# Decoder layer on one core: the transposes of the second half of the memory probabilities ahead of the next segment's second scores

### Which function is being tuned?

```python
q, k, v = map(seg, (q, k, v))                 # segments of 128 tokens, 16 heads of 64
k = jnp.concatenate([pmk, k], axis=2)         # 16 memory keys ahead of the 128
v = jnp.concatenate([pmv, v], axis=2)
scores = jnp.einsum('bhid,bhjd->bhij', q, k) * scale
...
scores = jnp.where(mask, scores, -1e+30)
attn = jax.nn.softmax(scores, axis=-1)
out = jnp.einsum('bhij,bhjd->bhid', attn, v)
out = out.transpose(0, 2, 1, 3).reshape(b * w, SEG, HEADS * DIM_HEAD)
out = out @ w_out.T
```

### Which lines change?

Two neighbouring entries of the order list change places: `M1` now stands ahead of `s1`. Since every engine walks the same list, TensorE's transposes of the memory probabilities and ScalarE's copy of them both come ahead of the scores `s1` and their exponentials. The number of entries is the same, so everything inserted by index keeps its index; where an insert falls between the two entries, what stands on each side of it changes. In the first segment of a tile `load` stands in front, and the square `ss` inserted at index 9 had `M1` behind it and now has `s1` behind it.

```diff
-ORDER = "g0 T2 s0 p0 n0 p1 T3 s1 M1 p2 r0 n1 A0 s2 t0 r1 p3 Y0 n2 t1 m0 s3 r2 p4 Y1 x0 n3 p5 x1 r3".split()
+ORDER = "g0 T2 s0 p0 n0 p1 T3 M1 s1 p2 r0 n1 A0 s2 t0 r1 p3 Y0 n2 t1 m0 s3 r2 p4 Y1 x0 n3 p5 x1 r3".split()
```

### What does the profiler show before the change?

How to read it: one execution, slowest core, us unless ns; L and a number is a source line. 1 busy time by engine, 2 the same in 40 slices (tenths; PEclk the granted TensorE clock), 3 DMA queues, 4 the chain that set the end, 5 groups by cost and what they waited for, 6 DMA issues and landing times. The chain is left out here.

```text
span 1656.8 us, 30152 instructions
## 1 busy us (share of the span) xinstructions
PE 1417.0 (86%) x10360; PEld 1006.9 (61%) x10360; DVE 916.3 (55%) x2391; ACT 835.6 (50%) x2367; POOL 612.3 (37%) x631
## 2 busy tenths in 40 slices
PE   3889988799998879979897899898778899999975
PEld 1556566567656656756565576566346577767643
DVE  5554564664656466466646565653343544566465
ACT  4546555555655555555445556455234444444422
POOL 1444443344444334433434444342342051221070
PEclk9999999899999989999999899898889999999988
DMA  6080101000110100011001001000841353344241
GB/s 193 2 275 20 38 20 49 33 21 19 64 38 20 50 32 21 20 64 39 13 26 63 19 21 47 19 11 27 304 178 48 105 198 100 115 145 137 90 137 42
DMA packets 101537, 118.60 MB, mean 72 GB/s; under 512 B 17943, under 2 KB 90180, under 8 KB 101393
## 3 DMA queue, kind: packets, MB, share of 16 engines
q1 hardware_dynamic: 81376, 75.80, 14.2%
q10 hardware_dynamic: 13872, 24.09, 4.4%
q0 software_dynamic: 6144, 16.79, 3.1%
HBM read 64.61 MB, written 52.04 MB: 70 GB/s over the span
## 5 line engine op out<-in xcount | busy, mean ns | idle before, releaser
L1354 ACT ACTIVATE probs<-ps_s,score_bias 128x144 f32<-128x144 f32 x512 | 187.6, 378 | 232.2 <-DVE score_bias L1234 232.1
L1102 PE MATMUL ps_work<-w_qkv_split,x_transposed_split 128*128 128x512 f16 x1152 | 287.3, 390 | 14.8 <-DVE x_transposed_split L1215 8.7
L1043 POOL TENSOR_TENSOR roped<-rot_cos,rot_sin 128x512 f32<-128x512 f32 x128 | 163.7, 1280 | 235.0 <-DVE rot_sin L1230 234.9
L1102 PEld LDWEIGHTS ps_work<-w_qkv_split,x_transposed_split 128*128 128x128 f16 x1152 | 112.3, 101 | 132.5 <-issue 34.5
L1052 POOL TENSOR_TENSOR probs<-probs,sum_reciprocal 128x512 f32<-128x512 f32 x128 | 137.7, 1076 | 138.1 <-DVE sum_reciprocal L1241 138.1
L1227 DVE TENSOR_TENSOR rot_cos<-ps_work,rope_scaled 128x512 f32<-128x512 f32 x128 | 87.7, 685 | 85.9 <-PE ps_work L1102 85.3
L1531 POOL DMA_INDIRECT x_scores<-values_by_expert,pair_place x64 | 61.9, 968 | 178.4 <-DMA values_by_expert<-pairs_out 127.3
L1234 DVE TENSOR_REDUCE score_bias<-ps_s 128x4 f32<-128x576 f32 x128 | 96.3, 752 | 54.5 <-PE ps_s L1124 53.3
L542 POOL TENSOR_TENSOR x_scores<-x_scores,x_max 128x1232 f32<-128x1232 f32 x32 | 72.3, 2260 | 144.1 <-DVE x_max L729 144.1
L1631 DVE SCALAR_TENSOR_TENSOR silu_gate<-ps_m,silu_gate 128x352 f32<-128x352 f32 (+2 forms) x102 | 57.2, 561 | 120.6 <-PE ps_m L1595 65.0
L1720 ACT ACTIVATE silu_gate<-ps_m 128x352 f32<-128x352 f32 (+2 forms) x102 | 50.3, 493 | 108.6 <-PE ps_m L1558 68.8
(11 more groups left out here) (230 smaller groups left out, 3131.4 us busy)
## 6 DMA issues: line engine op xcount, KB each, us to landing
expert_split<-expert_weights_split ACTq DMA_DIRECT2D x27, 384.0 KB, 2.6
tokens_by_expert<-zero_rows SPq DMA_DIRECT2D x2, 4992.0 KB, 25.2
x_then_y<-tokens_by_expert SPq DMA_DIRECT2D x78, 128.0 KB
values_by_expert<-pairs_out SPq DMA_DIRECT2D x78, 128.0 KB
x_then_y<-in_x SPq DMA_DIRECT2D x8, 512.0 KB, 4.4
x_rows<-x_heads_then_x SPq DMA_DIRECT2D x8, 512.0 KB, 4.9
x_split_rows<-x_transposed_split SPq DMA_DIRECT2D x8, 512.0 KB, 2.7
x_split_loaded<-x_split_rows SPq DMA_DIRECT2D x8, 512.0 KB, 6.4
```

The lines of the kernel that those rows point to most:

```text
L1043: pool.tensor_tensor(roped[:, k, :, :].rearrange("p h (s j) -> p s h j", s=2), rot_a[:, k % 2, :].rearrange("p (s h j) -> p s h j", s=2, h=8),
L1102: ins = pe.matmul(at, xT[:, s % 2, zx, h, :], wqkv[:, zw, h, ch * 512:(ch + 1) * 512], start=(h == 0 and z == 0), stop=(h == KD - 1 and z ...
L1354: ins = act.activation(prob[:, 4 * k + h, :], ps_s[:, h % 2, (h // 2) * NK:(h // 2 + 1) * NK], ACT.Exp, bias=nm[:, 4 * k + h:4 * k + h + 1 ...
```

### How long did it take before?

| | |
|---|---|
| median of 3 runs | 1657.33 us (1655.93 to 1659.48) |
| the profiled execution | 1659.04 us, span 1656.8 us |
| granted TensorE clock, mean | 0.946 |
| TensorE matmul (PE) | 1417.0 us busy, 86% of the span |
| VectorE (DVE) | 916.3 us, 55% |
| ScalarE (ACT) | 835.6 us, 50% |
| GpSimd (POOL) | 612.3 us, 37% |

### Did it help?

Faster: a run takes 2.8% less time than it did.

The changed kernel takes 1610.03 us (1609.46 to 1610.81) against 1656.63 us (1654.12 to 1659.48) for the kernel before: ratio 0.9719, 95% interval 0.9702 to 0.9735, or 46.6 us less. The forecast was 21 us less, with 1619 us as the lower end of its range: the direction was right, the size was too small by more than half.

What follows compares the result with a forecast made beforehand. TensorE was taken to pace the kernel where the change acts, its largest wait being 47.2 us for ScalarE's copy. Terms 17 + 8 - 4 = 21 us less gave 1636 us, range 1619 to 1652.

Steps and rivals of the forecast that it cites:

- three long waits: TensorE's waits at the mix (L1144) in three segments: about 5.9 us kept in each, 17 us less in all.
- one third: Share kept of the other 24 us of TensorE's waits for the copy at L1144: 8 us less.
- side effect: Every fourth segment, the next tile's square (L1318) ahead of s1's exponentials delays them about 1.4 + 0.6 us; 4 us lost.
- the first half of the reason: In a worst segment the mix, begun at 917.41, could begin near 911, when the rotation frees its output slot.
- The second half: The step after the mix (L590) needs ScalarE's normalisation, ending at 916.9; it ran at 923.03, so about 5.9 us kept.
- The way to a slower kernel: ScalarE waits for the square's load; seven segments lose 4 us each through the single score bank: 1664 us; slower 0.07.

### Why the forecast had the direction right and the size wrong

**The main cause.** TensorE paces the self-attention (busy for 997 of its 1157 us), and its largest wait there, 47.2 us in 14 of 32 segments, was for ScalarE's copy of the transposed memory probabilities. TensorE needs the copy for the product with the memory values, called the mix below. ScalarE took it behind the four exponentials of the next segment's second scores and behind what stood between: in three segments a norm of 2.07 us, in three others a square for which ScalarE waited 7.7 us in all for a load. The new order takes the copy first, and the wait falls to 1.6 us, with 46.6 us gained (1656.6 to 1610.0 us). With TensorE and all others in the new order but the copy put back behind the exponentials, the wait was 47.9 us and the kernel took 1667.0 us beside 1651.2 us for the kernel before (ratio 1.0088, 1.0063 to 1.0112). With only the step of the memory probabilities moved forward and nothing else moved, the kernel took 1620.7 us against 1655.7 us (ratio 0.9793, 0.9764 to 0.9822). By the ratio that is 34 us. So the early copy is worth about 34 us of the 45 to 47 us.

**The rest of the gain.** Swapping two entries of the list also carried the second scores behind the cross-attention steps that get mixed in between the two: its exponentials in segments 6 and 14, its norm in segments 9, 17 and 25. ScalarE now does these while it would otherwise wait for the reduction of the scores, and TensorE finds most of them ready: the waits for the cross-attention's exponentials fell from 14.6 to 6.4 us, and stayed at 14.9 us with the copy moved alone. Moving only the scores back, with the copy still behind them, gave 4 us (ratio 0.9976, 0.9960 to 0.9991). Both together, on the same chip, gave 45 us (ratio 0.9728, 0.9700 to 0.9756), where 34 and 4 add up to 38. The intervals leave open whether the remaining 7 us are more than noise; in the traces 37.8 and 7.0 us stand against 47.2 for both, so 2.4 us remain. A likely reason, not shown, is that with the copy still behind, its wait grew to 57.5 us. Where the norm moved with the scores, from the mix of segment 9 to that of segment 10, the changed kernel took 37.7 us, and 42.3 us with the copy moved alone.

**The step that failed.** The forecast split the 47.2 us into three long waits, from which it took 17 us, and 24 us of others, of which it kept one third, 8 us, "as the slot, the reduction or the exponentials bind next". No row stood behind the third. Even with only the step of the memory probabilities moved forward, 34 us came back, where these two terms had 25. With the two steps swapped in every segment but the three long ones, the kernel gained 23.1 us (ratio 0.9860, 0.9837 to 0.9882), where this term, less 4 us for a side effect, had 4. What was to bind next did not bind at that size: after the change the wait for the exponentials at the scores grew by 6.5 us, from 10.7 to 17.2, and that for the norm by 3.4 us, from 10.8 to 14.2. Part of the 23.1 us is not this term's: it holds the cross-attention's exponentials that moved too, and some of the clock, which the next paragraph takes up.

**What the sum left out.** In the stretch up to the last segment's last product TensorE's idle time fell by 36.8 us, and its busy time for nearly the same matmuls fell too, from 997.1 to 986.8 us. The forecast had no term for that. It was visible before: TensorE sat idle for 7.32 us ahead of the product of the memory values that began at 917.41 us, and then worked at half the clock. The windows of TensorE in the kernel before (length, busy, count, granted clock, DMA share, GB/s):

```profile
917.41:923.10 5.69, 5.69 (x49) 0.50 0.00 0
```

The same work in the changed kernel, with 0.99 us of idle ahead of it:

```profile
877.00:880.10 3.10, 3.10 (x49) 1.00 0.00 0
```

0.50 is the level of 1.2 GHz and 1.00 that of 2.4 GHz, and the same matmuls took 5.69 and 3.10 us. The Trainium skill, page "TensorE: Matmul & The Clock Gate", section "Part 1: The HAM clock gate", has TensorE's clock halved when the engine has been idle; these two windows agree. The idle time just ahead of one product does not settle the level by itself: in segment 24 of the changed kernel the mix took 2.08 us behind only 0.50 us of idle time, and 1.16 us behind the same 0.50 us in the kernel with the square put back.

**The three long waits.** The forecast gave them 17 us, by way of a bound: the mix could begin when the rotation freed its slot, and the step behind it only when ScalarE had normalised a tile. Its own rows give 923.03 - 916.92 = 6.1 us a segment where it has 5.9, and three times 5.9 is 17.7; the difference is about 1 us. With the swap in these three segments alone, the kernel gained 12.9 us (ratio 0.9922, 0.9891 to 0.9952), in which 17 lies. The size is not contradicted, and the first half of the reason was right: in the changed trace the mix begins at 876.99 and the rotation ends at 876.89 us. The second half was wrong. The forecast read the norm's place from the old trace, behind the exponentials; it moved ahead of them, and the step behind the product began at 879.98 us, as the product ended, without a wait.

**The side effect.** The forecast said that the square of the next tile would now wait for its load ahead of the exponentials, and that 4 us of it would reach the end. Both happened, and more than 4 us reached the end. With the square put back behind the exponentials the kernel took 1604.0 us beside 1651.2 us (ratio 0.9705, 0.9680 to 0.9731), which the ratios can't tell from the changed kernel's 0.9719. But its last mix begins 7.3 us earlier than in the changed kernel, and both traces of the changed kernel agree on that to 0.1 us. ScalarE waited 15.4 us in five places for the load in the changed kernel and 6.7 us in three with the square back. The cost falls where these waits were longest, in segments 8, 16 and 24: from one mix to the next 3.6, 3.5 and 1.9 us. With the square behind, the step into segment 9 took 29.8 us, and 29.5 us in another kernel that left it there, the one with only the step of the memory probabilities moved, against 33.4 us in the changed kernel. In segments 8 and 16 TensorE then waited 1.8 and 1.4 us at the next scores; in segment 24 it was 0.17 us, and most of the difference lay in the lower clock (28.2 us busy for nearly the same matmuls against 26.4). The row that the forecast read did not show when the load landed, since the square at 720.99 us of the old trace ran directly behind the last exponential.

The way to a slower kernel that the forecast named did not happen: there each of seven segments loses 4 us and the freed time only reappears as other waits. The list has six such segments, and three of them cost time. Its 1664 us does not follow from its own terms either: seven times 4 us with nothing won back gives 1685 us.

**The two halves.** The swap in three segments and the swap in the others gained 12.9 and 23.1 us, 36 together, and the full swap 45 to 47 us. In the traces the waits for the copy split cleanly, 24.7 us left in one and 24.5 us in the other, and the last mix begins 17.5 and 25.8 us earlier, 43.3 together, against 47.3 us for the full swap. The traces thus leave 4 us between them. The rest may lie in the comparison, as the kernel before measured 1651.2 us beside these two and 1655.7 us beside a later three kernels; that was not settled.

### What carries over to other kernels?

Where all engines walk one list, moving a step past its neighbour moves both of them past everything that is mixed in between: write out the interleaved list before costing a swap. A small copy that the pacing engine waits for belongs ahead of any work of its engine that waits for a long chain of others. Most of the wait came back here, where the next bound, read from the same trace, lay well ahead: of 45.6 us of waits taken away, TensorE's idle time fell by 36.8 us. Take off a share only where a row shows what binds. Work that ran at the lower clock behind a long wait can be won back as well, here 10.4 us of busy time. Work that waits for a load belongs behind the exponentials: with the square put back there, the last mix came another 7.3 us earlier.

### What did the runs show of the hardware that was not expected?

Small operations of VectorE took up to eight times their usual time beside GpSimd, and in the three long segments they stood ahead of the reduction that the exponentials wait for. The kernel before, the same operation three times, the second and the third as GpSimd adds the rotated halves, and the reduction:

```profile
906.06 0.16 DVE L332 SCALAR_TENSOR_TENSOR ln_tmp_b<-ln_tmp_b,ln_tmp_a 128x4 f32<-128x4 f32 x1
...
907.88 1.26 POOL L1043 TENSOR_TENSOR roped<-rot_cos,rot_sin 128x512 f32<-128x512 f32 x1 [4.64 <-DVE rot_sin L1230]
907.91 1.26 DVE L332 SCALAR_TENSOR_TENSOR ln_tmp_b<-ln_tmp_b,ln_tmp_a 128x4 f32<-128x4 f32 x1
...
910.91 1.26 POOL L1043 TENSOR_TENSOR roped<-rot_cos,rot_sin 128x512 f32<-128x512 f32 x1
911.00 1.19 DVE L332 SCALAR_TENSOR_TENSOR ln_tmp_b<-ln_tmp_b,ln_tmp_a 128x4 f32<-128x4 f32 x1
...
912.62 0.76 DVE L1234 TENSOR_REDUCE score_bias<-ps_s 128x4 f32<-128x576 f32 x1
```

0.16 us became 1.26 us, the length of GpSimd's addition, on 128 x 4 numbers. The Trainium skill, page "SBUF — State Buffer", section "SBUF: two separate sides", calls the port pair of the two engines an exclusive lock that is held for a whole instruction, also against an operation of VectorE with two inputs in SBUF; these rows agree. The two long ones add 2.1 us to VectorE's queue ahead of the reduction, of the 7.32 us that TensorE waited in this segment. No run here took the contention away, so what it costs the kernel was not measured.
